# A Mamba-2 scan stage laid out with channels on partitions instead of tokens

## What was changed

The scan product is turned round: `x_dt` is the stationary operand and `mix` the moving one, so that y comes out with channels on partitions, two heads side by side. The skip is a scalar_tensor_tensor of VectorE in the PSUM bank, the gate reads `zs` as the projection left it, and z and y are no longer transposed. ScalarE squares and multiplies by `norm_w`; the channels' squares are summed by GpSimd and by a product with a column of ones. W_out is multiplied in native fp32 straight from `w_raw`, unsplit; each group's product is scaled by its rstd and added to `x` by VectorE (`add_group`). The first group's segments, decays and turn of x are put into the projection. KV pair 1 stands whole behind the scan, with LayerNorm 2 inside it, and six filler matmuls are gone.

```diff
-            def scan_out(g):
-                pe.wait_ge(diag_done, GJ * (g + 1))
-                pe.wait_ge(x_dt_done, g + 1)
-                if g >= 1:
-                    pe.wait_ge(y_gated, g)
-                for b in range(NB):
-                    for j in range(GJ):
-
-                        o = b * GC + j * P
-                        pe.matmul(banks[6][0:T, o:o + P], xs[:, GJ * g + j, tok(b)], diag[:, g % 2, j, :],
-                                  start=b == 0 and j == 0, stop=False, skip_group_check=True)
...
-                        ins = pe.matmul(banks[6][0:T, o:o + HP], mix[:, g % 2, b, i, :], x_dt[:, g % 2, b, i, :],
-                                        start=False, stop=i == NH - 1, skip_group_check=True)
-                ins.then_inc(y_done, 1)
+            def scan_out(g):
+
+                pe.wait_ge(x_dt_done, g + 1)
+                if g >= 2:
+                    pe.wait_ge(gate_done, g - 1)
+                else:
+                    wait_read(pe, LAST_IN[Y_BANKS[g]])
+                for b in range(NB):
+                    pe.wait_ge(mix_done, NB * g + b + 1)
+                    for i in range(NH):
+                        a, o = i % 2 * HP, i // 2 * TOK + b * T
+                        ins = pe.matmul(banks[Y_BANKS[g % 2]][a:a + HP, o:o + T], x_dt[:, g % 2, b, i, :], mix[:, g % 2, b, i, :],
+                                        start=True, stop=True)
+                ins.then_inc(y_done, 1)
+
+            def variance(g):
+
+                pe.wait_ge(squares_done, g + 1)
...
+                for b in range(NB):
+                    ins = pe.matmul(banks[VAR_BANK][0:T, g * NB + b:g * NB + b + 1], squares[:, tok(b)], ones[:], start=True, stop=True)
+                ins.then_inc(var_done, 1)
+
+            def mixer_out(g):
+                pe.wait_ge(weighed_done, GJ * (g + 1))
+                for b in range(NB):
...
+                    for j in range(GJ):
+                        unit = ("out", GJ * g + j)
+                        if b == 0:
+                            wait_loaded(pe, unit)
+                        ins = pe.matmul(acc[b][0:T, :], weighed[:, g % 2, j, tok(b)], raw(unit), start=j == 0, stop=j == GJ - 1)
+                    ins.then_inc(r_done, 1)
+
+
             for g in range(NG):
+                if g == NG - 2:
+                    pe.wait_ge(cb_out, 4)
+                    segments(0)
                 for j in range(4):
+                    if g == NG - 1 and j == 3:
+                        turn_x(0)
                     project(1 + NBC + 4 * g + j)
...
-            for s in range(NG + 1):
-                if 0 < s < NG:
-                    segments(s)
-                if s < NG:
-                    turn_xz(s)
...
+            for s in range(NG):
+                if s + 1 < NG:
+                    segments(s + 1)
+                    turn_x(s + 1)
+                scan_out(s)
+                if s >= 1:
+                    variance(s - 1)
+                    mixer_out(s - 1)
+            variance(NG - 1)
+            mixer_out(NG - 1)
+
+            for s in range(GAP_STEPS):
                 keys(1, s)
+                if s == 2:
+                    turn_norm(NB)
                 values(1, s)
+                if s == 2:
+                    turn_norm(NB + 1)
...
-            for b in range(NB):
-                turn_norm(NB + b)
-            keep_busy(6, banks[0])
...
+                if g == NG - 1:
+                    decays(0)
+                    decays(1)
...
+            for s in range(NG):
+                if s + 1 < NG:
                     for b in range(NB):
-                        decays(NB * s + b)
-                    gate_tok(s)
...
+                        decays(NB * (s + 1) + b)
+                if s >= 1:
+                    roots(s - 1)
+                weigh(s)
                 split_hi(("scan", s))
...
+            def add_group(g):
                 v = g % 2
                 dve.wait_ge(rstd0_done, g + 1)
...
+                    dve.scalar_tensor_tensor(x[:, b, :], acc[b][0:T, :], rstd[:, v, b:b + 1], x[:, b, :],
+                                             ALU.mult, ALU.add).then_inc(added if g == NG - 1 else group_added, 1)
+
+            for b in range(NB):
+                steps(NB + b)
+            times_dt(0)
+            for s in range(NG):
+                if s + 1 < NG:
+                    times_dt(s + 1)
+                if s + 2 < NG:
                     for b in range(NB):
+                        steps(NB * (s + 2) + b)
+                skips(s)
+                gated(s)
+                split(("scan", s))
+                if s >= 1:
+                    add_group(s - 1)
```

More of the change, by code:

```diff
@@ L84, in stream_plan @@
         slots.append((("in", g), units, units))
[L85 to L88, removed]
+    for s in range(NG + 1):
+        units = [("out", GJ * (s - 1) + j) for j in range(GJ)] if s >= 1 else []
+        pair = [("k", 1), ("v", 1)] if s == NG else []
+        slots.append((("scan", s), pair + units, units + pair))
     units = [("q", h) for h in range(5)]
@@ L116 @@
 assert len(STREAM) % PIECE == 0 and sorted(STREAM) == sorted(u for _, _, used in SLOTS for u in used)
+PARTED = [u for u in STREAM if u[0] != "out"]
+PLACE = {u: i for i, u in enumerate(PARTED)}
 def split_slots():
@@ L122, in split_slots @@
     out, least = {}, 0
[L123 to L126, removed]
+    for i, u in enumerate(PARTED):
+        s = used_in[PARTED[i - NRING]] + 1 if i >= NRING else (0 if i < 7 else 1)
+        piece = INDEX[u] // PIECE - NRAW
+        if piece >= 0:
+            s = max([s] + [used_in[v] + 1 for v in STREAM[piece * PIECE:(piece + 1) * PIECE] if v[0] == "out"])
         least = max(least, s)
@@ L132 @@
 SPLIT = split_slots()
-HI_ENGINE = {u: "act" for u in STREAM}
-LO_ENGINE = {u: "pool" for u in STREAM}
-for _u in STREAM:
+HI_ENGINE = {u: "act" for u in PARTED}
+LO_ENGINE = {u: "pool" for u in PARTED}
+for _u in PARTED:
     if _u[0] in ("x", "z") and _u[1] >= GJ:
         LO_ENGINE[_u] = "dve"
-    if _u[0] == "down" or _u[0] == "out" and _u[1] >= 4 or _u in (("k", 0), ("v", 0)):
+    if _u[0] == "down" or _u in (("k", 0), ("v", 0)):
         LO_ENGINE[_u] = "dve"
@@ L157 @@
 CHUNK_NO = {u: c for c, u in enumerate(CHUNKS)}
+LAST_IN = {bank: max(c for c in range(NCH) if PROJ_BANKS[c % len(PROJ_BANKS)] == bank) for bank in PROJ_BANKS}
 CONVS = [c for c, u in enumerate(CHUNKS) if u[0] in ("bc", "x")]
@@ L258, in build @@
     x_dt = ms("x_dt", [T, 2, NB, NH, HP])
[L259 to L262, removed]
+    yz = ms("yz", [P, 2, GJ, TOK])
+    weighed = ms("weighed", [P, 2, GJ, TOK])
+    square = ms("square", [P, GJ, TOK])
+    squares = ms("squares", [P, TOK])
+    ones = ms("ones", [P, 1])
+    mean_sq = ms("mean_sq", [T, 2, NB])
     log_ms = ms("log_ms", [T, 2, NB])
     rstd0 = ms("rstd0", [T, 2, NB])
-    part = ms("part", [T, 3, NB])
+    part = ms("part", [T, 2, NB])
     rstd = ms("rstd", [T, 2, NB])
     eps = ms("eps", [T, 1])
-    yt_hi = ms("yt_hi", [P, GJ, TOK], F32R)
-    yt_lo = ms("yt_lo", [P, GJ, TOK], F32R)
     mix_ctx.close()
@@ L385, in wait_place, with wait_raw_read @@
     def wait_place(eng, unit):
-        if INDEX[unit] >= NRING:
-            eng.wait_ge(*used_up(STREAM[INDEX[unit] - NRING]))
+        if PLACE[unit] >= NRING:
+            eng.wait_ge(*used_up(PARTED[PLACE[unit] - NRING]))
     def wait_hi(eng, unit):
         eng.wait_ge(hi_done[HI_ENGINE[unit]], HI_COUNT[unit])
+    def wait_raw_read(eng, unit):
+        if unit[0] == "out":
+            eng.wait_ge(*used_up(unit))
+        else:
+            wait_split(eng, unit)
     def wait_split(eng, unit):
@@ L528, in keys @@
                 if p == 1 and s == 0:
+                    pe.wait_ge(decay_done, NB * NG)
+                elif p == 1 and s == 1:
                     pe.wait_ge(x_dt_done, NG)
-                elif p == 1 and s == 1:
-                    pe.wait_ge(decay_done, NB * NG)
                 elif p < 2 and s >= 2:
@@ L602, in _, with segments @@
                 project(c)
+            def segments(g):
+                for b in range(NB):
+                    U = NB * g + b
+                    pe.wait_ge(steps_hi_done, U + 1)
+                    pe.wait_ge(steps_lo_done, U + 1)
+                    if g >= 1:
+                        pe.wait_ge(decay_done, U - 1)
+                    bank = banks[2 + b][0:T, 0:NH * T]
+                    pe.matmul(bank, below[:], steps_hi[:, b].rearrange("s h t -> s (h t)"), start=True, stop=False)
+                    pe.matmul(bank, below[:], steps_lo[:, b].rearrange("s h t -> s (h t)"), start=False, stop=True).then_inc(seg_done, 1)
@@ new lines, in turn_x @@
+            def turn_x(g):
+                pe.wait_ge(silu_done, NBC + GJ * (g + 1))
+                if g >= 1:
+                    pe.wait_ge(x_dt_done, g)
+                else:
+                    wait_read(pe, LAST_IN[TURN_BANK])
+                for b in range(NB):
+                    for j in range(GJ):
```

(106 more changed lines are left out.)

204 lines of the change are left out of this document (35 added, 169 removed).

## The program it belongs to

```
...
y = jnp.einsum('blhps,blhs->blhp', states, Ch) + D_param[None, None, :, None] * x
y = y.reshape(Bb, Ll, D_SSM) * jax.nn.silu(z)
yg = y.reshape(Bb, Ll, G, D_SSM // G)
var = jnp.mean(yg * yg, axis=-1, keepdims=True)
y = (yg * lax.rsqrt(var + EPS)).reshape(Bb, Ll, D_SSM) * norm_w
return y @ W_out + b_out
```

## The kernel as it stood

| | |
|---|---|
| median of 3 runs | 446.47 us (445.1 to 447.38) |
| profiled execution | 445.75 us, span 443.9 us (slowest of 8 cores, 440.1 to 443.9) |
| TensorE busy | 409.4 us (92%) |
| VectorE busy | 308.1 us (69%) |
| ScalarE busy | 247.8 us (56%) |
| GpSimd busy | 145.7 us (33%) |
| granted TensorE clock of the cores | 0.946 to 0.957 |
| HBM read | 52.24 MB |

### Profiler output for the unedited kernel

The page is one execution under the profiler, slowest core; times in us unless marked ns, Lnnn a source line. Parts: engine busy times, 40 slices in busy tenths (PEclk is TensorE's granted clock), DMA queues, the critical chain, the costliest instruction groups (busy, mean ns, idle before and its releaser), DMA issues.

```text
span 443.9 us, 8164 instructions; the slowest of 8 cores (440.1 to 443.9 us)
## 1 busy us (share of the span) xinstructions
PE 409.4 (92%) x2880; PEld 375.7 (85%) x2880; DVE 308.1 (69%) x715; ACT 247.8 (56%) x599; POOL 145.7 (33%) x153
## 2 busy tenths in 40 slices
PE   6597999978787969999999999999999999999996
PEld 6586999957666858898999999988999999999994
DVE  2567999897887865856554645575797777876662
ACT  3437877763543435467656666755654554555440
POOL 4255500286345342446755556732000000000000
PEclk8889899995978879999999999999999999999999
DMA  7943555400622022240422224222276666556401
GB/s 185 275 135 106 179 184 175 143 3 10 204 72 71 1 72 72 72 126 19 143 72 75 72 72 144 72 72 73 72 247 201 202 205 195 190 186 212 145 1 41
DMA packets 11207, 53.21 MB, mean 120 GB/s; under 512 B 1552, under 2 KB 2112, under 8 KB 11168
## 3 DMA queue, kind: packets, MB, share of 16 engines
q1 hardware_dynamic: 10288, 51.28, 35.7%
q0 software_dynamic: 336, 0.65, 0.9%
q10 hardware_dynamic: 544, 0.77, 0.7%
HBM read 52.24 MB, written 0.46 MB: 119 GB/s over the span
## 4 chain that ended last, share of the span: by engine, by line
PE 74%; DVE 13%; ACT 4%; issue 3%; DMA 3%; POOL 1%; SPq 1%; DVEq 0%; ACTq 0%
PE bank L179 21%; PE bank L180 21%; PE bank L181 21%; DMA w_raw<-in_w_dram 3%; PE bank L664 3%; PE bank L767 2%; DVE part L1512 2%; DVE rstd L1514 2%; PE bank L656 1%; ACT square L1046 1%; DVE w_lo L1329 1%; DVE xn L1502 1%; DVE xn L1517 1%; DVE steps_lo L1458 1%; DVE conv L1420 1%
## 5 line engine op out<-in xcount | busy, mean ns | idle before, releaser
L179 PE MATMUL bank<-xt,w_hi 128*128 128x224 f32 x476 | 132.4, 278 | 4.1 <-DVE conv L1420 3.7
L180 PE MATMUL bank<-xt,w_hi 128*128 128x224 f32 x476 | 131.7, 277 | 0.0
L181 PE MATMUL bank<-xt,w_lo 128*128 128x224 f32 x476 | 131.0, 275 | 0.0
L908 ACT ACTIVATE w_hi<-w_raw 128x512 fp32r<-128x512 f32 x192 | 111.3, 625 | 9.0 <-DMA w_raw<-in_w_dram 6.6
L1193 POOL TENSOR_TENSOR w_lo<-w_raw,w_hi 128x512 fp32r<-128x512 f32 x61 | 77.9, 1296 | 101.9 <-ACT w_hi L908 101.9
L179 PEld LDWEIGHTS bank<-xt,w_hi 128*128 128x128 f32 x476 | 91.9, 193 | 8.1 <-issue 5.1
L180 PEld LDWEIGHTS bank<-xt,w_hi 128*128 128x128 f32 x476 | 92.0, 193 | 1.6
L181 PEld LDWEIGHTS bank<-xt,w_lo 128*128 128x128 f32 x476 | 92.1, 193 | 0.0
L1329 DVE TENSOR_TENSOR w_lo<-w_raw,w_hi 128x512 fp32r<-128x512 f32 x131 | 83.8, 691 | 6.7 <-ACT w_hi L908 6.6
L1162 ACT ACTIVATE silu<-bank 128x224 f32<-128x224 f32 x33 | 11.8, 357 | 53.2 <-PE bank L181 53.1
L1739 DVE TENSOR_TENSOR scaled<-silu,scale 128x224 f32<-128x224 f32 (+3 forms) x41 | 16.0, 389 | 27.8 <-ACT silu L1162 27.7
(11 more groups left out here) (209 smaller groups left out, 885.0 us busy)
## 6 DMA issues: line engine op xcount, KB each, us to landing
w_raw<-in_w_dram SPq DMA_DIRECT2D x63, 768.0 KB, 4.5
w_raw<-in_w_dram SPq DMA_DIRECT2D x3, 256.0 KB, 6.7
c_raw<-in_ctx_t_dram ACTq DMA_DIRECT2D x2, 376.0 KB, 8.1
x<-in_x_dram SPq DMA_DIRECT2D x2, 224.0 KB, 11.1
out_dram<-x SPq DMA_DIRECT2D x2, 224.0 KB, 2.5
b_out<-in_b_out_dram POOLq DMA_DIRECT2D x1, 224.0 KB, 8.8
par<-in_par_dram POOLq DMA_DIRECT2D x1, 148.0 KB, 7.8
mask_raw<-in_mask_dram POOLq DMA_DIRECT2D x1, 82.0 KB, 12.3
```

The source lines that it names most:

```text
L179: pe.matmul(out, w_hi, x_hi, start=start, stop=False)
L180: pe.matmul(out, w_hi, x_lo, start=False, stop=False)
L181: return pe.matmul(out, w_lo, x_hi, start=False, stop=stop)
L908: act.activation(hi(unit), raw(unit), ACT.Copy).then_inc(hi_done["act"], 1)
```

## Expected

TensorE's queue, stretched by waits, was taken as the bound. Eight groups at 9.1 us from 91 us, then KV pair 1, put queries at about 182 us instead of 191.9: 10 us less, 436.5 us, between 430 and 444.

## On the chip

Change in run time: -7.2%.

The changed kernel takes 414.77 us (median; 411.73 to 424.51), the kernel before 445.9 us beside it; the ratio is 0.9276, with a 95% interval of 0.9213 to 0.9338. The profiled execution took 414.09 us with a span of 412.1 us.

The account below looks back on a forecast made before the run.

Parts of the forecast that it names:

- The main cause: Scan stage: TensorE's queue stretched by waits on the chain through ScalarE and VectorE; the work hardly shrinks, the waits do.
- the price of TensorE's work: Scan stage: a group's TensorE cost, summed from spacings in the chain, 10.1 us before and 9.1 us after.
- A group before: TensorE per group, old kernel: skip 1.9, scan 2.8, turns 1.8, segments 0.8, W_out 2.8; 10.1 us.
- a group after: TensorE per group, new kernel: scan 3.3, x 0.6, segments 0.8, variance 0.4, W_out about 4; 9.1 us.
- the scan product: TensorE per group: from 2.8 us to about 3.3 us, with 16 records of 112 columns instead of 64.
- The last variance and product: End of scan stage: eight groups end at 164 us, the last variance and product at 169 us.
- The 2 us between KV pair 1 and the queries: After the scan: KV pair 1 ends at about 180 us, queries begin from about 182 us.
- the low clock as a risk of the new kernel: Scan stage: native products held at low clock, over 30 us added, 15 to 20 given back, 452 us; slower 0.06.
- W_out in native fp32: TensorE per group: 512 columns cost 0.9 to 1.1 us, four of them about 4 us.
- VectorE stays under it: Scan stage: VectorE and GpSimd need some 5.5 us a group and stay under TensorE's 9.1 us.
- the removed splits: W_out: 16 splits go; listed among the removed work without a price.
- KV pair 1 behind the scan: After the last product at 169 us: some 60 products at 0.17 us, done at about 180 us.

## Review

### Why the forecast had the right direction and a third of the size

Forecast were 436.5 us, at most down to 430; measured were 414.8 us.

**The main cause was named.** The forecast said that the work hardly shrinks and the waits do: TensorE no longer stands behind the chain of rstd and normalisation on ScalarE and VectorE. In the kernel before it stood still seven times until VectorE had normalised y, 11.0 us in all and up to 3.7 at once, and behind the three longest (2.0, 2.7 and 3.7 us) it ran at the lower clock. With one wait put back into the changed kernel (W_out's products wait for the rstd, all work as it was) it takes 443.05 us instead of 414.8: 28.3 of the 31.1 us are gone again. The other way round, the kernel before takes 438.3 us instead of 446.3 when the turn of y no longer waits for the normalisation (8.0 us less), and 428.3 us when the rstd's steps and the normalisation are left out as well (17.7 us less, 57% of the gain).

**VectorE's program order is part of it.** In the kernel before the pause of 3.7 us was the end of the chain itself: VectorE's last small step (1.07 us) and the normalisation (3.89). In the run with the wait put back a pause of 3.55 us held 0.8 us of ScalarE's steps and 0.5 us of VectorE's small steps; the other 2.1 us were VectorE's work on the next group, which stands ahead of the small steps. In the kernel before, with the turn of y freed alone, TensorE met VectorE's delay at the segments instead, in a pause of 4.06 us. How much of the 17.7 us is the wait and how much the VectorE work that went with it, the runs do not part.

**The step that failed is the price of TensorE's work.** The forecast took 1.41 us for the eight records of a scan product and 0.93 us for the four of a skip. Those rows stand behind a pause of 3.70 us, in a stretch with a granted clock of 0.50, so they are prices at 1.2 GHz. At 2.4 GHz the same eight records took 0.75 us, from 171.25 to 172.00 us. A group before is so worth 7.4 us and not 10.1, and a group after 6.2 us and not 9.1. The difference of the two was nearly right (1.0 forecast, 1.2 measured), by luck: the scan product was to become 0.5 us dearer and became 0.6 cheaper, and skip and transposes, priced too high, made up for it. The price level itself was wrong, and it told two things wrongly:

- It hid the size of the waste. Eight groups at 10.1 us and KV pair 1 fill 91 of the 100 us between projection and queries and leave little to win. At 7.4 us they fill 67, and pauses and low clock were 34 of 102.9 us. After the change they were 12 of 70.4.
- It put the last W_out product at 169 us, and it ended at 145.4. The new stage was priced at 9.1 us a group throughout, as if it would not run at the higher clock.

From projection to queries the forecast had 91 us, and the kernel took 70.4. The eight groups' work was 23 us less. The last variance and product were counted twice (5 us), since eight groups at 9.1 us hold all eight of them and the way from 164 to 169 us adds them once more. The 2 us between KV pair 1 and the queries did not come. Against these stood 6.8 us of pauses and low clock in the scan stage (56.2 us for 49.4 of work), which the forecast had at nothing, and 3.2 us more for KV pair 1.

The forecast did treat the low clock as a risk of the new kernel, with native products held there through the stage. On the slowest core one of the eight groups ran so: W_out took 6.57 us from 124.41 us on, behind a pause of 1.52 us that ended with VectorE's addition to `x`. (The 452 us named for that case do not follow from its own terms either; 446 us, 30 more and 15 to 20 back are 456 to 461.) The low clock was a cost of the old kernel: from 89 to 185 us the granted clock was 0.84 before, and 0.94 in the new scan stage. Of the 32.2 us by which the queries came earlier, some 12 are work that no longer ran slow, 10 idle time and 10 less work. The Trainium skill, in "TensorE: Matmul & The Clock Gate", section "HAM oscillation — how this bites in real kernels", tells of a loop over tiles whose waits send the clock down anew in every tile. The trace agrees in six of eight groups: in the run with the rstd wait put back, W_out's eight records behind pauses of 3.55 to 4.85 us take 5.1 to 6.3 us instead of 3.66, and behind the two pauses of 1.6 us they take 3.66.

**The scan product was dearest misjudged.** Forecast were 3.3 us for its 16 records of 112 columns, measured 0.92. Some 1.6 us of the miss is the clock: at the ratio of 0.75 to 1.41 us, 3.3 becomes 1.75. The other 0.8 us is that a record with 64 columns of weights and 112 of data came every 0.058 us, where 64 columns of data with 112 of weights needed 0.094. Over eight groups the term is 19 us off; W_out in native fp32, forecast at about 4 us, took 3.53, and that is luck: the rows behind the estimate were at the low level, where the same products took up to 6.6 us.

**"VectorE stays under it" was half true.** It was to need 5.5 us a group, as GpSimd did (43.9 us for eight), and was busy for 51.7 of 56.2 us, 6.5 a group. It did not stop TensorE often, but it has no room: 8.3 us more of ready work on VectorE, with the ScalarE and GpSimd work that goes with it, made the kernel 11.4 us slower, and the same amount with VectorE and ScalarE waiting for each other's part 25.3 us slower. TensorE does have room: with the z transposes, a product in place of the skip and the old order of operands put back, 15 us more of products cost 7.3 us, and with them the clock stayed at 1.00 from 80 to 150 us. So the removed splits, which the forecast listed without a price and so put at nothing, carried a part of the gain. How the parts share it can't be said in a sum, as each of them opens or closes the same pauses: the costs measured one by one (28.3, 25.3 and 7.3 us) come to far more than 31.1.

**KV pair 1 behind the scan did not run clean.** It was to take 11 us and took 14.2 (145.4 to 159.6) for some 9 us of products and transposes. TensorE paused 0.48 us for the drain of k and 2.19 us for LayerNorm's `xn`, and 12 products behind that pause came every 0.21 us instead of 0.12. The chain of waits leads from there to a weight transfer:

```profile
142.16 5.57 DMA w_raw<-in_w_dram
147.86 0.43 issue
148.29 1.13 ACT w_hi L904 x2
149.42 0.38 ACT k_hi L929
```

The piece could not be fetched before W_out of group 6 had been read from its place, and ScalarE's rounding of its units stands ahead of the drain of k. That this costs the 3 us is read from the chain; a run that splits these units later was not made.

### What to carry to other kernels

Before a duration goes into a sum, read the granted clock of its stretch, and look for the same instruction behind no pause: a price taken behind a wait may be twice the engine's own, and it hides just the waste that one is looking for. Where a small result of slow engines (here a factor for each row) stands between two products of TensorE, multiply first and scale afterwards, and keep the chain a whole turn of work away. When TensorE must wait for such a result, count what stands ahead of it in the other engine's program order, and not only the chain; one wait in the wrong place was worth 28 of 443 us. Then ask which engine has no room left, since a microsecond of its work or a dependence in its order costs its own length and the slow clock behind it.

### What the runs showed of the hardware that was not expected

- W_out's products ran slow behind some short pauses and not behind others. In the changed kernel with VectorE's extra work, 1.19 us of idle time came before W_out in 6.65 us; with the rstd wait put back, 1.60 us of idle time came before W_out in 3.66 us. So the length of that one pause does not settle it. In the first case TensorE had paused four times more (0.29, 0.23, 0.54 and 0.84 us) since the W_out before, in the second not once; these runs don't say what decides.
- Native fp32 products with 64 columns of weights go fast: 16 records of 112 data columns in 0.92 us at full clock, 0.058 us each, though one weight load record is 0.137 us long. In the old order of operands (112 columns of weights, 64 of data) eight took 0.75 us, 0.094 each. The guess that neighbours in opposite halves of the partitions overlap was tried in one group, by an order in which most neighbours share a half, and moved it by 0.05 us (1.04 against 0.99). A product's own two records share a half in either order, so the guess is not ruled out. The cause stays open.
- VectorE's tiny steps on 112x2 elements took 0.16 us each at 129.8 to 130.0 us in the changed kernel and 1.06 us at 120.6 us, where GpSimd was busy making `mix`; `steps_lo` took 1.27 us on average. With the small steps and the normalisation left out of the kernel before (some 30 us of VectorE), the 16 instructions that make the diagonal matrices took 1.23 us each instead of 0.37, 19.0 us instead of 5.3, so time that had stood in the rows of the small steps moved to these. The Trainium skill, in "SBUF — State Buffer", section "Who interferes with whom", says that "only the shared port pair causes contention, and it's an exclusive lock", held by VectorE or GpSimd. The trace fits it, with a step of 1.06 us beside GpSimd instructions of 1.1 us and steps of 0.16 us beside none, but no run here took GpSimd's work away.
